# Attention's first batch set up without a phase of its own: q/k split on VectorE, stacks loaded in two halves, TensorE's other work between the natural lots

## The chip, the cores and the metric

One core of a Trainium2 chip runs the whole program. The metric is device time in microseconds (us), the median of the runs shown; lower is better.

## The reference, cut to what matters

Two layers follow each other over 16 sequences of 512 nodes with 128 features. The first is attention with relations, an encoder tail (norm, feed forward, norm), the second a graph attention encoder. Only the first layer's attention is touched:

```python
q, k = src @ Wq + bq, src @ Wk + bk
...
attn = softmax(einsum('bhid,bhjd->bhij', q, k) / sqrt(dh))
for r in range(4):
    v_r = src @ Wv[r] + bv[r]
    out += einsum('bhij,bhjd->bhid', attn * (adj == r), v_r)
attn_out = out @ Wo + bo
```

There are 8 heads of 16 features. The adjacency holds 0 and 1 only here, so the kernel runs its two-relation form (`general=False`); a form for other values is compiled behind a test and not run.

## The kernel before, in words

The program is a row of phases, each closed by a barrier of all engines, a clearing of its semaphores and a second barrier: `setup` (two identity matrices, made on GpSimd, line 869), `attention` (line 54), a test of the adjacency, the encoder tail and the graph layer. Work crosses no phase boundary.

Attention takes one batch (sequence) after the other. q and k are each written as a sum of three bf16 parts: the value rounded, the rest rounded, the rest of the rest. `part_dram` takes the parts to DRAM in one store, and twelve loads (`load_stacks`, line 212, SyncE) read them back in another order as `q_stack` and `k_stack`: six blocks of 16 rows each, [99 rows, 8 heads, 512]. One matmul over these rows gives a head's scores at nearly fp32 precision. Rows 96 to 98 of the stacks take the negated row maxima (in q) and ones (in k).

For each batch and each group of four heads there are eight **natural lots** (`natural`, line 666): a lot is two bf16 matmuls into the two banks of `nat_ps`, and VectorE takes the maximum of each bank (`take_nat`, line 480). After eight lots VectorE splits the maxima in three (`split_max`, 487), TensorE turns them (`turn_max`, 638), ScalarE and VectorE copy half each into `q_stack` (`take_max`, 359 and 503). Only then come the transposed scores (`scores`, 679), ScalarE's exponentials (`exp_pair`, 386), the mask on VectorE and GpSimd (516, 296), and the sums with v (`gather`, 693).

A steady step of one batch has eight units; the natural lots, v, q/k and masks of later batches are spread over them by hand. The work ahead of the first step is written out separately on each engine. TensorE, lines 714 to 745: `turn_x(0)`, q, k (each waits until ScalarE has emptied the bank `misc`), four projections of v (each waits for VectorE's `take_v`), two `turn_mask`, `turn_x(1)`, q and k of batch 1, then the wait for the stacks (737), eight lots, `turn_max`, two lots, scores. ScalarE, lines 393 to 409: `take_x`, `take_qk` twice, `take_rest` (second part), two mask copies, the same for batch 1, two `make_neg`, `measure_adj`, `take_max`, exponentials. GpSimd, lines 258 to 311: four memsets of `v_stat`, four casts of adj, then `split_qk` (first rest) and `split_rest` (third part) for batch 0 and for batch 1. VectorE, lines 463 to 547: the v weights' difference, `take_v` four times, the ones rows of both `k_stack`, the lots. SyncE, lines 188 to 250: nine loads (x, four for q/k, adj, three for v and the output), x of batch 1, the stacks of batch 0, adj 1, x 2, the store of the mask term (`store_neg`), the stacks of batch 1. An engine runs its list in order, so each wait holds all behind it.

At unit 3 of the first step TensorE waits for the stacks of batch 1 (line 771), and for ScalarE's copy of the maxima.

Of the kernel before, what the change touches and what calls it, by code (L numbers as in the profile page):

```python
# [12 lines left out]
P = 128  # L13
# [40 lines left out]
def attention(nc, B, x, adj, weights, attn_dram, neg_dram, part_dram, consts, general):  # L54
# [24 lines left out]
    with phase(nc) as (ctx, sems):  # L79
# [44 lines left out]
        miscb = misc[:].bitcast(BF16)  # L124

        w_in, wv_in, waits_passed = sem("w_in"), sem("wv_in"), sem("waits_passed")
        pool_waits_passed = sem("pool_waits_passed")
# [5 lines left out]
        parts_out = sem("parts_out")  # L133
        stack_loaded = sem("stack_loaded")
        v_done = sem("v_done")
# [46 lines left out]
        def _(sp):  # L182
# [6 lines left out]
            with nc.allow_non_contiguous_dma(reason="columns of biases"):  # L189
# [3 lines left out]
                sp.dma_start(bk_col[:], bk.rearrange("(p a) -> p a", a=1)).then_inc(w_in, 16)  # L193
            sp.dma_start(adj_in[:], adj[0].rearrange("(c p) j -> p c j", p=P)).then_inc(adj_loaded, 16)
            sp.dma_start(wv[:], Wv[0:NV].rearrange("r p n -> p r n")).then_inc(wv_in, 16)
            sp.dma_start(bv_rows[:], bv[0:NV].partition_broadcast(P)).then_inc(wv_in, 16)
            sp.dma_start(wo[:], Wo).then_inc(wv_in, 16)

            sp.sem_inc(attn_stored, 16)
# [12 lines left out]
            def load_stacks(n, p):  # L212
                after(parts_ready, n + 1)
                after(stack_loaded, n * 2 * len(PARTS) * 16)
                sp.dma_start(part_dram, qk_part[:]).then_inc(parts_out, 16)
                after(parts_out, (n + 1) * 16)
                if not (isinstance(n, int) and n < 2):
                    after(st_done, (n - 1) * UNITS * 2)
                for s, (pq, pk) in enumerate(PARTS):
                    for stack, part, t in ((q_stack[p], pq, 0), (k_stack[p], pk, 1)):  # L220
                        sp.dma_start(stack[s * DH:(s + 1) * DH, :, :],
                                     part_dram[:, part, t, :].rearrange("(h d) n -> d h n", d=DH)).then_inc(stack_loaded, 16)

# [32 lines left out]
        @block.gpsimd  # L256
        def _(pool):
            for p in range(2):


                nc.gpsimd.memset(v_stat[p][:, :, 0, :, :], 0.0 if general else 1.0).then_inc(v_fill, 1)
                nc.gpsimd.memset(v_stat[p][:, :, 1:, :, :], 0.0).then_inc(v_fill, 1)
# [21 lines left out]
            def split_rest(n):  # L284

                pool.wait_ge(part1_ready, n + 1)
                nc.gpsimd.tensor_tensor(qk_part[:, 2], qk_rest[:], qk_part[:, 1], ALU.subtract).then_inc(parts_ready, 1)
# [17 lines left out]
            else:  # L305
                for c in range(CH):
                    cast_adj(0, True, c)
                split_qk(0)
                split_rest(0)
            split_qk(1)  # L310
# [18 lines left out]
        @block.scalar  # L329
        def _(act):  # L330
            def take_x(n):
                act.wait_ge(x_turned, n + 1)
                nc.scalar.activation(xT[:], misc[:], ACT.Copy).then_inc(xT_ready, 1)

            def take_qk(n, t):
                act.wait_ge(qk_done, n * 2 + t + 1)
                act.wait_ge(parts_ready, n)
                act.wait_ge(parts_out, n * 16)
                for out in (qk[:, t, :], qk_part[:, 0, t, :]):
                    nc.scalar.activation(out, misc[:], ACT.Identity, bias=(bq_col, bk_col)[t][:, 0:1]).then_inc(qk_ready, 1)  # L340

            def take_rest(n):
                act.wait_ge(rest_ready, n + 1)
                nc.scalar.activation(qk_part[:, 1], qk_rest[:], ACT.Copy).then_inc(part1_ready, 1)
# [55 lines left out]
            take_qk(1, 0)  # L400
            take_qk(1, 1)
# [9 lines left out]
            def step(b, p, first=False, last=False, b2=True, b3=True):  # L411
                for u in range(UNITS):
# [14 lines left out]
                    if u == 4 and b2:  # L427
                        take_qk(b + 2, 0)
                    if u == 5 and b2:
                        take_qk(b + 2, 1)  # L430
                    if u == 6 and not last:
# [28 lines left out]
        @block.vector  # L460
        def _(dve):
            if not general:
                dve.wait_ge(wv_in, 16 * 3)
# [4 lines left out]
                dve.wait_ge(v_ready, 3)  # L468
            dve.wait_ge(v_fill, 6 if general else 4)

# [62 lines left out]
            def note_adj(n):  # L533
                dve.wait_ge(dist_ready, n + 1)
                nc.vector.tensor_tensor(consts["dist_max"][:], consts["dist_max"][:], dist_sum[:],
                                        ALU.max).then_inc(dist_used, 1)

            for c in range(CH):
                take_v(0, 0, c, True)
            for p in range(2):  # L540
                nc.vector.memset(k_stack[p][KROWS:STACK, :, :], 1.0).then_inc(stack_ones, 1)
            for k in range(NPG):
# [70 lines left out]
        def _(pe):  # L613
# [98 lines left out]


            turn_x(0)
# [12 lines left out]
            pe.wait_ge(v_ready, V0 + CH)  # L727
            for k in range(NMASK):
                if k:
                    pe.wait_ge(mask_ready, k)  # L730
                turn_mask(0, k)
            pe.wait_ge(mask_ready, NMASK)
            turn_x(1)
            project_qk(1, 0)
            pe.wait_ge(qk_ready, 6)
            project_qk(1, 1)
            pe.wait_ge(stack_loaded, 2 * len(PARTS) * 16)
            pe.wait_ge(stack_ones, 2)
# [129 lines left out]

def setup(nc, consts):

    with phase(nc) as (ctx, sems):
        zeroed, made = sems.new("zeroed"), sems.new("made")
        block = ctx.enter_context(nc.Block())

        @block.gpsimd
        def _(pool):
            for k, name in enumerate(("ident_f", "ident_b")):
                m = consts[name]
                nc.gpsimd.memset(m[:], 0.0).then_inc(zeroed, 1)
                pool.wait_ge(zeroed, k + 1)  # L880
                nc.gpsimd.affine_select(out=m[:], in_=m[:], compare_op=ALU.not_equal, fill=1.0, base=0,
                                        pattern=[[-1, P]], channel_multiplier=1).then_inc(made, 1)
            pool.wait_ge(made, 2)

# [805 lines left out]
def program(nc, inputs, out):  # L1690
# [12 lines left out]
    with ExitStack() as ctx:  # L1703
# [33 lines left out]
```

## Time and profile before

| | us |
|---|---|
| runs before: median (lowest to highest) of 3 | 1329.77 (1329.73 to 1330.39) |
| the profiled execution's own time | 1330.88 |
| its span, first to last instruction | 1329.1 |
| TensorE busy in the span | 1178.0 (89%) |
| VectorE / ScalarE / GpSimd busy | 948.8 / 757.5 / 631.5 |
| mean granted TensorE clock | 0.972 |

Busy times are of the whole span; the change lies ahead of the first scores, at 60.5 us. PE is TensorE, DVE VectorE, ACT ScalarE, POOL GpSimd, SP SyncE; PEld is TensorE's weight load. A row of the timeline gives start, duration, engine, line, operation, tiles, count, and in brackets how long the engine was idle before it and on whom it waited. A wait for several semaphores is put down to the one that came last.

### The profile page before, as it was taken

Reading aid. Unit: us, or ns where it says so; the run is one execution under the profiler, and the core shown is the slowest. Engines: PE = TensorE matmul, PEld = TensorE weight load, DVE = VectorE, ACT = ScalarE, POOL = GpSimd, SP = SyncE. Lnnn points to the kernel's source line nnn. Section 1 sums busy time; section 2 is a strip of 40 time slices with the busy share of each in tenths; the row PEclk is TensorE's granted clock in tenths of the full one; section 3 lists DMA queues with packets and bytes.
Section 4 is the critical chain, followed back from the end, with each engine's and each line's share of the span. In section 5 each row is a group of like instructions: output and inputs, shape, how many; then the busy total and the mean of one; then the engine's idle time right before and its main releaser. Section 6 shows DMA issues by size and latency. Waiting matters only on the chain. (4 is left out here: it accounts for less than half of the span.)

```text
span 1329.1 us, 23544 instructions
## 1 busy us (share of the span) xinstructions
PE 1178.0 (89%) x7244; PEld 600.5 (45%) x7244; DVE 948.8 (71%) x2170; ACT 757.5 (57%) x1129; POOL 631.5 (48%) x464
## 2 busy tenths in 40 slices
PE   5599999999999999999999929999569999999995
PEld 2133333333333333333233206777437767677674
DVE  2588888888888888888888715555267877877852
ACT  2266666667566766666665515555246756656651
POOL 4165656665566656566655425554101333233242
PEclk9999999999999999999999968999779999999998
DMA  4916526553654375347524022221322232223110
GB/s 107 151 42 114 95 95 102 95 101 93 113 87 99 82 134 87 92 89 132 87 80 59 24 76 72 82 85 64 95 80 96 76 107 87 79 95 99 60 48 25
DMA packets 88187, 115.83 MB, mean 87 GB/s; under 512 B 9664, under 2 KB 61248, under 8 KB 88128
## 3 DMA queue, kind: packets, MB, share of 16 engines
q1 hardware_dynamic: 88128, 115.12, 38.5%
q8 instruction: 28, 0.46, 0.1%
q14 instruction: 31, 0.25, 0.1%
HBM read 81.54 MB, written 33.55 MB: 87 GB/s over the span
## 5 line engine op out<-in xcount | busy, mean ns | idle before, releaser
L296 POOL TENSOR_TENSOR masked_f<-probs_f,maskT_f 128x1024 f32<-128x1024 f32 x128 | 272.5, 2129 | 277.1 <-DVE masked_f L516 110.0
L485 DVE TENSOR_REDUCE row_max_f<-nat_ps_f 128x1 f32<-128x512 f32 x512 | 327.1, 683 | 81.6 <-PE nat_ps_f L676 79.1
L390 ACT ACTIVATE probs_f<-st_ps_f 128x1024 f32<-128x1024 f32 x256 | 251.2, 1023 | 85.9 <-PE st_ps_f L689 84.6
L676 PE MATMUL nat_ps_f<-k_stack_f,q_stack_f 96*128 96x512 bf16 x512 | 169.5, 395 | 39.9 <-DVE row_max_f L485 18.0
L516 DVE TENSOR_TENSOR masked_f<-probs_f,maskT_f 128x1024 f32<-128x1024 f32 x128 | 171.9, 1343 | 5.7 <-issue 3.4
L706 PE MATMUL out_ps_f<-masked_f,v_stat_f 128*32 128x512 f32 x1024 | 141.9, 604 | 3.0 <-POOL masked_f L296 3.0
L706 PE MATMUL out_ps_f<-probs_f,v_stat_f 128*32 128x512 f32 x1024 | 137.2, 608 | 0.5
L676 PEld LDWEIGHTS nat_ps_f<-k_stack_f,q_stack_f 96*128 96x128 bf16 x512 | 40.2, 98 | 215.4 <-DVE row_max_f L485 144.3
L689 PE MATMUL st_ps_f<-q_stack_f,k_stack_f 99*128 99x512 bf16 x512 | 135.3, 383 | 0.4
L1438 ACT ACTIVATE g_E<-g_tm,g_neg_top 128x512 f32<-128x512 f32 x128 | 90.6, 710 | 25.1 <-issue 12.1
L1599 DVE SCALAR_TENSOR_TENSOR g_tm<-g_a_ps,g_col,g_a 128x512 f32<-128x512 f32 x128 | 86.8, 741 | 25.3 <-ACT g_col L1425 16.9
L277 POOL TENSOR_SCALAR adj_is_f<-adj_in_f 128x512 bf16<-128x512 int32 x64 | 95.1, 1487 | 5.0 <-DMA adj_in_f<-in_adj 5.0
L1605 DVE CUSTOM_DVE_ANT_0 g_tm<-g_tm,g_neg 128x512 f32<-128x512 f32 x128 | 80.5, 684 | 0.0
L689 PEld LDWEIGHTS st_ps_f<-q_stack_f,k_stack_f 99*128 99x128 bf16 x512 | 47.7, 98 | 61.7 <-issue 15.5
L1521 PE MATMUL g_f_ps<-g_E,g_whs 128*128 128x512 f32 x128 | 62.2, 632 | 9.2 <-POOL g_whs L1371 9.2
L1563 PE MATMUL g_y_ps<-g_w_ff,g_rT 128*128 128x128 f32 x512 | 67.7, 275 | 0.8 <-ACT g_rT L1456 0.8
L362 ACT ACTIVATE q_stack_f<-nat_ps_f 3x1024 bf16<-3x1024 bf16 x32 | 32.5, 1016 | 62.5 <-PE nat_ps_f L642 62.5
L1143 PE MATMUL t_y_ps<-t_w,t_gT 128*128 128x128 f32 x512 | 67.6, 275 | 0.0
L1532 PE MATMUL g_o_ps<-g_whs,g_E 128*128 128x128 f32 x512 | 67.6, 275 | 0.0
L1532 PEld LDWEIGHTS g_o_ps<-g_whs,g_E 128*128 128x128 f32 x512 | 63.5, 192 | 7.2 <-issue 7.2
L1554 PE MATMUL g_f_ps<-g_yT,g_w_ff 128*128 128x512 f32 x128 | 62.3, 621 | 3.1 <-ACT g_yT_b L1451 3.1
L1563 PEld LDWEIGHTS g_y_ps<-g_w_ff,g_rT 128*128 128x128 f32 x512 | 62.3, 192 | 1.6 <-ACT g_rT L1456 1.6
(140 smaller groups left out, 1903.3 us busy)
## 6 DMA issues: line engine op xcount, KB each, us to landing
adj_in_f<-in_adj SPq DMA_DIRECT2D x16, 1024.0 KB, 5.1
g_neg<-neg SPq DMA_DIRECT2D x32, 512.0 KB, 3.4
part<-qk_part_f SPq DMA_DIRECT2D x16, 768.0 KB, 3.3
q_stack_f<-part SPq DMA_DIRECT2D x96, 128.0 KB, 6.3
k_stack_f<-part SPq DMA_DIRECT2D x96, 128.0 KB, 6.9
neg<-neg_out_f SPq DMA_DIRECT2D x16, 512.0 KB, 11.0
x_in_f<-in_x SPq DMA_DIRECT2D x16, 256.0 KB, 2.8
attn<-attn_sb_f SPq DMA_DIRECT2D x16, 256.0 KB, 2.1
```

Of the source, the lines that this page charges most:

```text
L277: nc.gpsimd.tensor_scalar(adj_is[:, rows], adj_in[:, rows], value, None, op).then_inc(adj_cast, 1)
L296: nc.gpsimd.tensor_tensor(masked[:, u % 2, 2:4, :], probs[:, u % 2, 2:4, :], maskT[p][:, 0, u % CH, :].rearrange("p (a n) -> p a n", a=1). ...
L390: nc.scalar.activation(probs[:, u % 2, 2 * pair:2 * pair + 2, :], st_ps[:, 2 * pair:2 * pair + 2, :], ACT.Exp, scale=SCALE).then_inc(exp_d ...
L485: nc.vector.tensor_reduce(row_max[:, g, k // 2, c:c + 1], nat_ps[:, j, :], AX_X, ALU.max).then_inc(nat_used, 1)
L516: nc.vector.tensor_tensor(masked[:, slot, 2 * pair:2 * pair + 2, :], probs[:, u % 2, 2 * pair:2 * pair + 2, :], maskT[p][:, r, u % CH, :]. ...
L676: nc.tensor.matmul(nat_ps[:, j, :], q_stack[p][0:KROWS, h, c * P:(c + 1) * P], k_stack[p][0:KROWS, h, :], start=True, stop=True).then_inc( ...
L689: last = nc.tensor.matmul(st_ps[:, 2 * pair + i, :], k_stack[p][0:STACK, h, jc * P:(jc + 1) * P], q_stack[p][0:STACK, h, :], start=True, s ...
L706: last = nc.tensor.matmul(out_ps[32 * i:32 * i + 32, :], v_stat[p][:, jc, t, g * HPG + i, :], src[:, i, :], start=(jc == 0 and t == 0), st ...
L1438: nc.scalar.activation(E[l][:, c, :], tm[l][:, c, :], ACT.Exp, bias=neg_top[l][:, c:c + 1], accum_out=sums[l][:, c:c + 1]).then_inc(exp_do ...
L1532: nc.tensor.matmul(o_ps[:, i, :], E[1][:, c, i * P:(i + 1) * P], whs[1][:, c, :], start=(c == 0), stop=False)
L1563: nc.tensor.matmul(y_ps[:, i, :], rT[:, f, i * P:(i + 1) * P], w_ff2_sb[:, f, :], start=(f == 0), stop=False)
L1599: nc.vector.scalar_tensor_tensor(out=tm[l][:, c, :], in0=a_ps[l][:], scalar=col08[l][:, c:c + 1], in1=a02[l][:], op0=ALU.add, op1=ALU.max) ...
```

## The change: what it does

- `setup` and its phase go. GpSimd makes the identities at the head of attention's own block, and TensorE's first transposes wait for them (`made`).
- The three v and output loads and adj 0 are issued by ScalarE ahead of its other work instead of by SyncE.
- k of batch 0 is projected into a bank of `st_ps` right behind q, without waiting for ScalarE.
- The split of batch 0's q and k into parts goes from GpSimd to VectorE and is done for q and k apart (two subtractions each; ScalarE's copy in two).
- The ones rows of `k_stack` are set at the head of VectorE's list, ahead of all; batch 0's `take_v` come behind the split.
- Batch 0's stacks are loaded in 24 transfers: heads 0 to 3 with a semaphore of their own, then heads 4 to 7. The first lots wait only for the first half; lots of the second group wait for the rest.
- Masks 0 and 1 of batch 0, `turn_x(1)` and q and k of batch 1 move on TensorE behind natural lots 0, 1, 3, 5 and 7.
- ScalarE's `measure_adj(0)` goes ahead of the masks, `make_neg` ahead of batch 1's `take_rest`.

```diff
@@ scalar, ahead of all else
+            nc.scalar.dma_start(wv[:], Wv[0:NV].rearrange("r p n -> p r n")).then_inc(wv_in, 16)
+            nc.scalar.dma_start(bv_rows[:], bv[0:NV].partition_broadcast(P)).then_inc(wv_in, 16)
+            nc.scalar.dma_start(wo[:], Wo).then_inc(wv_in, 16)
+            nc.scalar.dma_start(adj_in[:], adj[0].rearrange("(c p) j -> p c j", p=P)).then_inc(adj_loaded, 16)
@@ sync: load_stacks
+                if isinstance(n, int) and n == 0:
+                    load_rows(p, slice(0, HPG), first_half_loaded)
+                    load_rows(p, slice(HPG, HEADS), stack_loaded)
+                else:
+                    load_rows(p, slice(0, HEADS), stack_loaded)
@@ gpsimd
+            if not general:
+                make_identities(nc, pool, consts, zeroed, made)
...
-                split_qk(0)
-                split_rest(0)
             split_qk(1)
             split_rest(1)
@@ scalar
             take_x(0)
-            take_qk(0, 0)
-            take_qk(0, 1)
-            take_rest(0)
+            take_qk(0, 0, misc[:])
+            take_qk(0, 1, st_ps[:, 0, :])
...
+                for t in range(2):
+                    act.wait_ge(first_rest, t + 1)
+                    nc.scalar.activation(qk_part[:, 1, t], qk_rest[:, t], ACT.Copy).then_inc(first_part1, 1)
+            if not general:
+                measure_adj(0, True)
             for k in range(NMASK):
                 take_mask(0, 0, k, True)
             take_x(1)
...
-            take_rest(1)
             if not general:
                 make_neg(0, 0, 0)
                 make_neg(0, 0, 1)
-                measure_adj(0, True)
+            take_rest(1)
             take_max(0, 0, 0)
@@ vector
+            for p in range(2):
+                nc.vector.memset(k_stack[p][KROWS:STACK, :, :], 1.0).then_inc(stack_ones, 1)
...
+                for t in range(2):
+                    dve.wait_ge(qk_ready, 2 * (t + 1))
+                    nc.vector.tensor_tensor(qk_rest[:, t], qk[:, t], qk_part[:, 0, t], ALU.subtract).then_inc(first_rest, 1)
+                for t in range(2):
+                    dve.wait_ge(first_part1, t + 1)
+                    last = nc.vector.tensor_tensor(qk_part[:, 2, t], qk_rest[:, t], qk_part[:, 1, t], ALU.subtract)
+                last.then_inc(parts_ready, 1)
             for c in range(CH):
                 take_v(0, 0, c, True)
@@ tensor
+            if not general:
+                pe.wait_ge(made, 2)
             turn_x(0)
             pe.wait_ge(w_in, 16 * 4)
             project_qk(0, 0)
+            nc.tensor.matmul(st_ps[:, 0, :], wk[:], xT[:], start=True, stop=True).then_inc(qk_done, 1)
             pe.wait_ge(qk_ready, 2)
-            project_qk(0, 1)
-            pe.wait_ge(qk_ready, 4)
...
+            pe.wait_ge(first_half_loaded, 2 * len(PARTS) * 16)
             for k in range(NPG):
                 natural(0, 0, 0, k)
+                if k == 0:
+                    pe.wait_ge(v_ready, V0 + CH)
+                    turn_mask(0, 0)
+                if k == 1:
+                    for m in range(1, NMASK):
+                        pe.wait_ge(mask_ready, m)
+                        turn_mask(0, m)
+                if k == 3:
+                    pe.wait_ge(mask_ready, NMASK)
+                    turn_x(1)
+                if k == 5:
+                    project_qk(1, 0)
+                if k == 7:
+                    pe.wait_ge(qk_ready, 6)
+                    project_qk(1, 1)
+            pe.wait_ge(stack_ones, 2)
             turn_max(0, 0)
+            pe.wait_ge(stack_loaded, 2 * len(PARTS) * 16)
             for k in range(2):
                 natural(0, 0, 1, k)
             scores(0, 0, 0, True)
@@ program
-        setup(nc, consts)
         attention(nc, B, x, adj, attention_weights, attn_dram, neg_dram, part_dram, consts, general=False)
```

## Rows read from the trace of the kernel before

**Rows 1.** Stretches: length, busy us of PE, PEld, DVE, ACT, POOL, PEclk, DMA share, GB/s.
```profile
22.00:44.00 22.00, 8.40 (x27) 3.42 (x27) 7.79 (x4) 10.01 (x12) 5.43 (x3) 1.00 0.80 113
90.00:150.00 60.00, 55.47 (x371) 19.43 (x367) 49.42 (x77) 40.27 (x48) 36.32 (x19) 1.00 0.40 82
```

**Rows 2.** Timeline, first 24 us: start us, us, engine line op.
```profile
0.72 0.20 POOL L879 MEMSET ident_f<- 128x128 f32 x1 [0.29 <-POOLq L1727]
3.27 1.28 ACT L333 ACT_TABLE_LOAD   x1 [3.27 <-PEq L51]
6.16 1.11 PE L618 MATMUL misc_f<-ident_f,x_in_f 128*128 128x128 f32 x4 [6.16 <-DMA x_in_f<-in_x]
7.31 0.60 ACT L333 ACTIVATE xT_f<-misc_f 128x512 f32<-128x512 f32 x1 [2.75 <-PE misc_f L618]
10.14 0.69 ACT L340 ACTIVATE qk_f<-misc_f,bq_col_f 128x512 f32<-128x512 f32 x1 [2.23 <-PE misc_f L623]
...
11.46 2.07 PE L623 MATMUL misc_f<-xT_f,wk_f 128*128 128x512 f32 x2 [1.35 <-ACT qk_part_f L340]
17.78 2.12 POOL L282 TENSOR_TENSOR qk_rest_f<-qk_f,qk_part_f 128x1024 f32<-128x1024 f32 x1
...
23.36 0.33 SPq L215 DMA_DIRECT2D part<-qk_part_f  x1
```

**Rows 3.** Timeline 20 to 44 us: ones rows, a mask's turning, the first stacks' twelve loads.
```profile
22.80 3.47 DVE L541 MEMSET k_stack_f<- 3x4096 bf16 x1 [0.91 <-issue]
24.10 1.03 PE L634 MATMUL misc_f<-ident_b,adj_is_f 128*128 128x128 bf16 x8 [1.12 <-ACT maskT_f L350]
26.68 0.32 SPq L221 DMA_DIRECT2D q_stack_f<-part  x1
31.78 0.43 SPq L221 DMA_DIRECT2D k_stack_f<-part  x1
42.52 1.03 PE L676 MATMUL nat_ps_f<-k_stack_f,q_stack_f 96*128 96x512 bf16 x2 [8.96 <-DMA k_stack_f<-part]
```

**Rows 4.** DMA busy tenths, 40 slices of 26 to 44 us.
```profile
DMA  0002899999999999999999999999999971000095
```

**Rows 5.** Timeline: the natural lots, the maxima, the first scores, the clock.
```profile
43.16 11.04 DVE L485 TENSOR_REDUCE row_max_f<-nat_ps_f 128x1 f32<-128x512 f32 x16 [12.61 <-PE nat_ps_f L676]
48.09 1.21 PE L676 MATMUL nat_ps_f<-k_stack_f,q_stack_f 96*128 96x512 bf16 x2 [0.19 <-DVE row_max_f L485]
55.13 1.87 PE L642 MATMUL nat_ps_f<-ident_b,max_part_f 128*3 128x128 bf16 x16 [1.65 <-DVE max_part_f L500]
57.03 1.02 ACT L362 ACTIVATE q_stack_f<-nat_ps_f 3x1024 bf16<-3x1024 bf16 x1 [15.11 <-PE nat_ps_f L642]
60.50 1.91 PE L689 MATMUL st_ps_f<-q_stack_f,k_stack_f 99*128 99x512 bf16 x4
66.47 0.78 PE L676 MATMUL nat_ps_f<-k_stack_f,q_stack_f 96*128 96x512 bf16 x2
```

**Rows 6.** Timeline 200 to 206 us: VectorE's two-input multiply beside GpSimd's cast.
```profile
202.22 1.49 POOL L277 TENSOR_SCALAR adj_is_f<-adj_in_f 128x512 bf16<-128x512 int32 x1
202.87 1.21 DVE L516 TENSOR_TENSOR masked_f<-probs_f,maskT_f 128x1024 f32<-128x1024 f32 x1
```

**Rows 7.** Timeline 228 to 234 us: the same multiply beside GpSimd's subtraction.
```profile
229.40 2.14 POOL L282 TENSOR_TENSOR qk_rest_f<-qk_f,qk_part_f 128x1024 f32<-128x1024 f32 x1 [1.17 <-ACT qk_part_f L340]
230.97 1.65 DVE L516 TENSOR_TENSOR masked_f<-probs_f,maskT_f 128x1024 f32<-128x1024 f32 x1
```

**Rows 8.** Timeline: batch 1's second part, its store, first load, first use.
```profile
37.08 1.06 ACT L344 ACTIVATE qk_part_f<-qk_rest_f 128x1024 bf16<-128x1024 f32 x1 [2.23 <-POOL qk_rest_f L282]
43.69 0.40 SPq L215 DMA_DIRECT2D part<-qk_part_f  x1
52.88 0.32 SPq L221 DMA_DIRECT2D q_stack_f<-part  x1
80.06 0.59 PE L676 MATMUL nat_ps_f<-k_stack_f,q_stack_f 96*128 96x512 bf16 x2 [0.29 <-ACT q_stack_f L362]
```

More of the change, by code:

```diff
@@ L124, in attention @@
         miscb = misc[:].bitcast(BF16)
+        zeroed, made = sem("zeroed"), sem("made")
+        first_rest, first_part1 = sem("first_rest"), sem("first_part1")
         w_in, wv_in, waits_passed = sem("w_in"), sem("wv_in"), sem("waits_passed")
@@ L133, in attention @@
         parts_out = sem("parts_out")
-        stack_loaded = sem("stack_loaded")
+        stack_loaded, first_half_loaded = sem("stack_loaded"), sem("first_half_loaded")
         v_done = sem("v_done")
@@ L193, in _ @@
                 sp.dma_start(bk_col[:], bk.rearrange("(p a) -> p a", a=1)).then_inc(w_in, 16)
[L194 to L197, printed above, removed]
             sp.sem_inc(attn_stored, 16)
@@ L218, in load_stacks, with load_rows @@
                     after(st_done, (n - 1) * UNITS * 2)
+                if isinstance(n, int) and n == 0:
[3 more added lines that the diff above has]
+                    load_rows(p, slice(0, HEADS), stack_loaded)
+            def load_rows(p, heads, loaded):
                 for s, (pq, pk) in enumerate(PARTS):
                     for stack, part, t in ((q_stack[p], pq, 0), (k_stack[p], pk, 1)):
-                        sp.dma_start(stack[s * DH:(s + 1) * DH, :, :],
-                                     part_dram[:, part, t, :].rearrange("(h d) n -> d h n", d=DH)).then_inc(stack_loaded, 16)
+                        sp.dma_start(stack[s * DH:(s + 1) * DH, heads, :],
+                                     part_dram[:, part, t, :].rearrange("(h d) n -> d h n", d=DH)[:, heads, :]).then_inc(loaded, 16)
             def store_neg(n):
@@ L284, in split_rest @@
             def split_rest(n):
-                pool.wait_ge(part1_ready, n + 1)
+                pool.wait_ge(part1_ready, n + (1 if general else 0))
                 nc.gpsimd.tensor_tensor(qk_part[:, 2], qk_rest[:], qk_part[:, 1], ALU.subtract).then_inc(parts_ready, 1)
@@ L333, in take_x, with take_qk @@
                 nc.scalar.activation(xT[:], misc[:], ACT.Copy).then_inc(xT_ready, 1)
-            def take_qk(n, t):
+            def take_qk(n, t, src):
                 act.wait_ge(qk_done, n * 2 + t + 1)
@@ L393, in _ @@
             take_x(0)
-            take_qk(0, 0)
-            take_qk(0, 1)
-            take_rest(0)
+            take_qk(0, 0, misc[:])
+            take_qk(0, 1, st_ps[:, 0, :])
+            if general:
+                take_rest(0)
+            else:
+                for t in range(2):
[3 more added lines that the diff above has]
+                measure_adj(0, True)
             for k in range(NMASK):
@@ L399, in _ @@
             take_x(1)
-            take_qk(1, 0)
-            take_qk(1, 1)
-            take_rest(1)
+            take_qk(1, 0, misc[:])
+            take_qk(1, 1, misc[:])
             if not general:
@@ L427, in step @@
                     if u == 4 and b2:
-                        take_qk(b + 2, 0)
+                        take_qk(b + 2, 0, misc[:])
                     if u == 5 and b2:
-                        take_qk(b + 2, 1)
+                        take_qk(b + 2, 1, misc[:])
                     if u == 6 and not last:
@@ L468, in _ @@
                 dve.wait_ge(v_ready, 3)
-            dve.wait_ge(v_fill, 6 if general else 4)
             def take_v(n, p, c, first=False):
@@ L536, in note_adj @@
                                         ALU.max).then_inc(dist_used, 1)
+            if not general:
[6 more added lines that the diff above has]
+                last.then_inc(parts_ready, 1)
+            dve.wait_ge(v_fill, 6 if general else 4)
             for c in range(CH):
                 take_v(0, 0, c, True)
-            for p in range(2):
-                nc.vector.memset(k_stack[p][KROWS:STACK, :, :], 1.0).then_inc(stack_ones, 1)
             for k in range(NPG):
@@ L711, in _ @@
             V0 = 0 if general else 3
+            if not general:
+                pe.wait_ge(made, 2)
             turn_x(0)
@@ L726, in _ @@
                 project_v(0, c)
[L727 to L738, printed above, removed]
+            pe.wait_ge(first_half_loaded, 2 * len(PARTS) * 16)
             for k in range(NPG):
                 natural(0, 0, 0, k)
+                if k == 0:
[14 more added lines that the diff above has]
+            pe.wait_ge(stack_ones, 2)
             turn_max(0, 0)
+            pe.wait_ge(stack_loaded, 2 * len(PARTS) * 16)
             for k in range(2):
@@ L866, in _, with make_identities @@
             project_out(B - 1)
[L869 to L883, printed above, removed]
+def make_identities(nc, pool, consts, zeroed, made):
+    for k, name in enumerate(("ident_f", "ident_b")):
+        m = consts[name]
+        nc.gpsimd.memset(m[:], 0.0).then_inc(zeroed, 1)
+        pool.wait_ge(zeroed, k + 1)
+        nc.gpsimd.affine_select(out=m[:], in_=m[:], compare_op=ALU.not_equal, fill=1.0, base=0,
+                                pattern=[[-1, P]], channel_multiplier=1).then_inc(made, 1)
 def feed_forward_loads(sp, w1_sb, w2_sb, w1, w2, loaded):
```

4 lines of the change are left out of this document (2 added, 2 removed).

## The prediction

> **What bounds the kernel now.** The page's own chain of waits covers only the last stage, so it does not tell what the head of the program costs. I read the stretches first. From 90 to 150 us TensorE is busy 55.5 of 60 us: a steady step is TensorE's, and its short waits are on work of the same step, so whatever moves the first scores moves every later step, and the stages behind, by as much. From 22 to 44 us TensorE is busy 8.4 of 22 [rows 1]. The timeline then shows what it waits for. Attention's block opens at 3.27 us, behind a barrier, while GpSimd had begun the identities at 0.72 [rows 2]. q's bank is full just before 10.14, but the subtraction that splits q and k starts at 17.78, on GpSimd, behind four casts; the parts go to DRAM at 23.36 [rows 2]. The twelve stack loads are issued from 26.68 on, and TensorE's first natural lot starts at 42.52, after 8.96 us idle on them [rows 3]. The DMA engines are full from about 28.0 to 40.7 [rows 4], so that wait is one of transfer, not of issue. Then VectorE sets the pace: 16 maxima in 11.04 us, a lot every 1.39, TensorE idle 0.19 in each; the first scores come at 60.50 [rows 5]. All 60 us are one chain: x, q/k, split, DRAM and back, lots, maxima, scores. I price the change on it, on the old time axis.
>
> **The start.** Without the setup phase attention's block can open where setup's did, at 0.72: 2.55 us sooner [rows 2], between nothing and all of it. I take all, as the barrier's end is what the opening waits for. The identities are made within the 2.9 us that x needs to arrive (3.27 to 6.16) [rows 2]. ScalarE now issues four loads first: at the 0.46 us between stack loads (5.1 for eleven steps) [rows 3] and 1.28 for its table [rows 2] it is free 3.1 us after opening, and x is turned after 4.0 [rows 2]: hidden. Those loads run beside x and the q/k weights instead of behind them. Lower bound nothing, upper 1.4 (x's 2.9 us half as long again); I take 0.4, nearer nothing, as the bytes are the same. **Net -2.15.**
>
> **The split.** k's matmul follows q's at 10.1 without ScalarE's copies between: 2.07 more, 12.2. The two copies took 1.3 (10.14 until k's matmul could start at 11.46) [rows 2]: 13.5. VectorE has no 512-column subtraction in the trace; its 1024-column two-input operation takes 1.21 [rows 6], so between 0.6 (half) and 1.06 (half of GpSimd's 2.12 [rows 2]); I take 0.68, VectorE's own row being the nearer. ScalarE's copy of 512 columns is 0.60 [rows 2]. Rest, copy, rest: 0.68 + 0.60 + 0.68, with 0.1 between, gives 15.55; the store follows at 15.7 instead of 23.36. **-7.65.** q's half runs beside k's. VectorE must first set the ones rows, two of 3.47 with 0.9 before each [rows 3], and v's difference, about 0.6: from 0.72 that ends at 10.1, or 12.65 on the old axis; q's rest is then done by 13.35, just ahead of k's at 13.5. With that cover gone each us late counts in full. The four v projections fall behind the split, into the 13 us until the lots; at most a q projection and a subtraction each, 4 x 2.75, they fit.
>
> Here a lock could speak against the move: VectorE's subtractions run while GpSimd casts adj. The row says no: a two-input multiply started inside a cast and took its ordinary 1.21 [rows 6]. Beside GpSimd's own two-input subtraction the same multiply took 1.65 [rows 7]. So I take nothing. The Trainium skill, page "SBUF — State Buffer", section "Who interferes with whom", states that a VectorE instruction with two SBUF inputs and a GpSimd instruction that reads SBUF exclude each other, the later waiting for the earlier. Rows 7 agree; rows 6 do not.
>
> **The halves.** From the first load's issue to the first lot it is 15.84 us [rows 3], of which 12.7 are transfer [rows 4]. Half the bytes: 9.5, or **-6.35**. Bounds: nothing, if a half-size load costs as much as a whole one; -7.1 if only issue counts (5.1 to the twelfth, then 3.6 of lead, one transfer and landing). I take the bytes, because the engines were full. The second half lands some 6 us after the first, long before its first use behind the lots. SyncE issues 24 instead of 12 loads, 5.6 us more; behind them stand adj 1 and x 2, wanted much later.
>
> **What no longer hides.** Before, masks, x 1 and batch 1's q and k ran while the stacks came. Now they stand between lots. A lot leaves TensorE 0.19 free [rows 5], plus what the next bank's reader allows. Stepping through two banks: mask 0 (1.03 [rows 3]) delays the next lot 0.55, mask 1 0.75 (its bank waits for ScalarE), x 1 (1.11 [rows 2]) 0.85, q (2.07) 1.8. **+3.95**, from about 0.9 at the upper clock to 5.3, all of it laid bare.
>
> Behind the last lot: before, VectorE's split of the maxima left a gap of 1.65, the turning took 1.87, ScalarE's `take_max` began 3.55 after the last lot [rows 5]. Now k of batch 1 comes first (2.07), then ScalarE's copies (1.3), GpSimd's subtraction (2.15), ScalarE's `take_rest` (1.0 until the next may start): `take_max` stands behind all that in ScalarE's list, at 6.55. **+3.0**, against 0.4 if ScalarE were free; its list excludes that. Lots of the second group and scores wait for it.
>
> **Sum.** -2.15 - 7.65 - 6.35 + 3.95 + 3.0 = -9.2. The profiled execution's 1330.88 becomes 1321.7; it stood 1.11 above the median, so the median 1329.77 becomes 1320.6.
>
> **Rivals.**
> - *A half load costs a whole one* (many more transfers, the same wait): +6.35, 1327.0. For it: the first load's data come only 1.3 us after issue, so each transfer has a fixed part. Against: full engines [rows 4]. The Trainium skill, page "DMA: Bandwidth & Descriptors", section "Rules for kernel authors", advises joining small transfers, as under 64 KB one pays mostly overhead. Chance 0.09.
> - *The lock holds for casts too*: two subtractions on the path wait for up to a cast of 1.49 [rows 6] each, +3.0, 1323.6. Against it rows 6. The Trainium skill's page "SBUF — State Buffer", as told above, would have it so. Chance 0.07.
> - *Batch 1's stacks are late at unit 3.* From `take_max`'s start: third part, store and 3.3 us to the first load (as 23.36 to 26.68), then 15.84: landed at +21.6. First use was 19.56 after the first scores [rows 5, 8], which are +3.5: +23.0. Margin 1.4. Before, the store needed 9.2 us (43.69 to 52.88) behind adj, x and the mask term [rows 8]; if the mask term now alone did as much, 4.5 are lost: 1325.1. Chance 0.10.
> - *TensorE's clock rises during the lots.* The granted clock column reads 1.00 throughout [rows 1], but a lot's pair takes 1.03 at 42.52 and 0.59 at 80.06 [rows 3, 8]: the lower level, 1.2 of 2.4 GHz, until about 66.4, six gapless us after the first scores [rows 5]. Denser lots might raise it sooner: the inserted work shrinks, -4, 1316.6. Against: it stayed low through all the lots of before. Chance 0.11.
> - *The opening gives nothing*, the block starting as late as before: 1323.2. Chance 0.02.
> - *Slower: the clock stays low in the first step.* `take_max` now leaves TensorE a longer pause ahead of the first scores. Work at the lower level takes twice as long, so a rise more than 18 us later than the 6 of before eats the 9.2; 25 us later gives 1333. Against: the stretch behind the first scores is unchanged and gapless. Chance 0.03.
>
> **How the numbers follow.** The forecast itself has 0.55 (1317 to 1324 by its bounds); halves as wholes together with late stacks, 1331.5, has 0.03. A measurement tells 0.2% (2.7 us) from no change. Faster: 0.55 + 0.07 + 0.10 + 0.11 + 0.02 and two thirds of the first rival, 0.91; within it the rest of that rival and the double case, 0.06; slower 0.03. The range reaches from the early clock with the best loads, 1313.5, to the first rival, 1327.0.
>
> **What would show it.** In the changed profile: x's load issued near 0.7; the parts' store near 13.2; first lot near 26, not 32; lots spread over some 15 us with the inserted work between; ScalarE's `take_max` directly behind `take_rest`; first scores near 51.3; no wait on stacks at unit 3; from there the old distances. A first lot after 30, a VectorE subtraction above 1 us, or a step of other length would make it wrong.

## The result, and the profile after

| | before | after |
|---|---|---|
| median of 5 runs, us (lowest to highest) | 1329.73 (1326.11 to 1330.39) | 1320.62 (1319.63 to 1323.21) |
| the profiled execution, us (its span) | 1330.88 (1329.1) | 1322.50 (1320.7) |
| mean granted TensorE clock | 0.972 | 0.957 |

The change takes 9.11 us off the median: a ratio of 0.9943, with a 95% interval of 0.9925 to 0.9961. The profiled pair differs by 8.38. Of that, 7.88 are there at the first scores (60.50 before, 52.62 after) and 7.87 at the first use of batch 1's stacks (80.06 and 72.19); the last 0.5 comes in later stages.

The timeline of the changed kernel from its start to the first lot, which answers to [rows 2, 3]:

```profile
0.73 0.44 SPq L190 DMA_DIRECT2D x_in_f<-in_x  x1
2.30 0.46 ACTq L338 DMA_DIRECT2D adj_in_f<-in_adj  x1
2.71 0.43 SPq L195 DMA_DIRECT2D bk_col_f<-in_L_gnn_bk  x1
4.42 1.09 PE L641 MATMUL misc_f<-ident_f,x_in_f 128*128 128x128 f32 x4 [4.42 <-DMA x_in_f<-in_x]
10.15 2.07 PE L646 MATMUL misc_f<-xT_f,wq_f 128*128 128x512 f32 x2 [4.64 <-DMA bk_col_f<-in_L_gnn_bk]
...
13.64 0.91 DVE L557 TENSOR_TENSOR qk_rest_f<-qk_f,qk_part_f 128x512 f32<-128x512 f32 x1 [3.60 <-ACT qk_part_f L349]
15.27 0.73 DVE L557 TENSOR_TENSOR qk_rest_f<-qk_f,qk_part_f 128x512 f32<-128x512 f32 x1 [0.72 <-ACT qk_part_f L349]
15.92 1.69 DVE L560 TENSOR_TENSOR qk_part_f<-qk_rest_f,qk_part_f 128x512 bf16<-128x512 f32 x2
17.78 0.33 SPq L212 DMA_DIRECT2D part<-qk_part_f  x1
21.11 0.33 SPq L225 DMA_DIRECT2D q_stack_f<-part  x1
30.02 1.03 PE L699 MATMUL nat_ps_f<-k_stack_f,q_stack_f 96*128 96x512 bf16 x2 [7.32 <-DMA k_stack_f<-part]
```

x is asked for 2.54 us sooner and turned 1.74 sooner. Then TensorE idles 4.64 us, and the last thing to arrive is the smallest, the column `bk_col`: q's matmul starts at 10.15, **later** than before, where it started at 8.05, right behind ScalarE's copy of x:

```profile
8.05 2.05 PE L623 MATMUL misc_f<-xT_f,wq_f 128*128 128x512 f32 x2 [0.78 <-ACT xT_f L333]
```

From there the chain is faster: 7.63 us to the store, 8.91 from the first stack load to the first lot.

The issues of the first 13 us, of the kernel before (first fence) and the changed one: what, engine and operation, count, size, median us from issue to landing.

```profile
adj_in_f<-in_adj SPq DMA_DIRECT2D x1, 1024.0 KB, 6.0
bk_col_f<-in_L_gnn_bk SPq DMA_DIRECT2D x1, 0.5 KB, 2.4
```

```profile
adj_in_f<-in_adj ACTq DMA_DIRECT2D x1, 1024.0 KB, 9.4
bk_col_f<-in_L_gnn_bk SPq DMA_DIRECT2D x1, 0.5 KB, 7.4
```

Half a KB takes 7.4 us in place of 2.4. The timeline again, lots to first scores [rows 5]:

```profile
30.66 1.29 DVE L501 TENSOR_REDUCE row_max_f<-nat_ps_f 128x1 f32<-128x512 f32 x2 [7.50 <-PE nat_ps_f L699]
32.37 1.29 DVE L501 TENSOR_REDUCE row_max_f<-nat_ps_f 128x1 f32<-128x512 f32 x2 [0.42 <-PE nat_ps_f L699]
34.52 2.68 DVE L501 TENSOR_REDUCE row_max_f<-nat_ps_f 128x1 f32<-128x512 f32 x4 [0.86 <-PE nat_ps_f L699]
37.79 2.68 DVE L501 TENSOR_REDUCE row_max_f<-nat_ps_f 128x1 f32<-128x512 f32 x4 [0.58 <-PE nat_ps_f L699]
39.54 1.91 PE L646 MATMUL misc_f<-xT_f,wq_f 128*128 128x512 f32 x2
41.92 2.48 DVE L501 TENSOR_REDUCE row_max_f<-nat_ps_f 128x1 f32<-128x512 f32 x4 [1.44 <-PE nat_ps_f L699]
43.49 1.02 PE L646 MATMUL misc_f<-xT_f,wk_f 128*128 128x512 f32 x2
45.41 1.05 PE L665 MATMUL nat_ps_f<-ident_b,max_part_f 128*3 128x128 bf16 x16 [0.90 <-DVE max_part_f L516]
48.06 1.06 ACT L353 ACTIVATE qk_part_f<-qk_rest_f 128x1024 bf16<-128x1024 f32 x1 [0.35 <-POOL qk_rest_f L288]
49.14 1.02 ACT L371 ACTIVATE q_stack_f<-nat_ps_f 3x1024 bf16<-3x1024 bf16 x1
50.25 1.01 PE L699 MATMUL nat_ps_f<-k_stack_f,q_stack_f 96*128 96x512 bf16 x2 [3.79 <-ACT q_stack_f L371]
52.62 1.91 PE L712 MATMUL st_ps_f<-q_stack_f,k_stack_f 99*128 99x512 bf16 x4
54.83 0.32 SPq L225 DMA_DIRECT2D q_stack_f<-part  x1
72.19 0.59 PE L699 MATMUL nat_ps_f<-k_stack_f,q_stack_f 96*128 96x512 bf16 x2 [0.29 <-ACT q_stack_f L371]
```

The starts of VectorE's maxima show the inserted work: a lot is 1.39 us [rows 5], two are 2.78, and what is above that is +0.32 for mask 0 (30.66 to 32.37), +0.76 for mask 1, +0.49 for x 1, +1.35 for q, together +2.92. `take_max` stands directly behind `take_rest`, as forecast, and TensorE's 3.79 us of idleness wait for it. The last row shows no wait on batch 1's stacks. The same matmul of q or k takes 1.91 at 39.54 and 1.02 at 43.49: TensorE is at its lower level (1.2 GHz) for the one and at the upper (2.4) for the other, and low again at 50.25.

### The profile page after: what moved, and what is told of

It is laid out like the page before. It is cut to its first block and busy times, and to the rows that moved or that the text cites. A ratio compares the mean times of both kernels' runs of the same rounds, so it can differ in the third digit from the quotient of the medians.

```text
span 1320.7 us, 23523 instructions
## 1 busy us (share of the span) xinstructions
PE 1172.9 (89%) x7244; PEld 600.4 (45%) x7244; DVE 953.1 (72%) x2174; ACT 758.1 (57%) x1130; POOL 628.1 (48%) x462
## 5 line engine op out<-in xcount | busy, mean ns | idle before, releaser
L1165 PEld LDWEIGHTS t_y_ps<-t_w,t_gT 128*128 128x128 f32 x512 | 62.4, 192 | 0.5 <-issue 0.5
```

Of the source, the lines that this page charges most:

```text
L1165: nc.tensor.matmul(y_ps[p][:, c, :], gT[p][:, f, c * P:(c + 1) * P], w2_sb[:, f, :], start=(f == 0), stop=False)
```

## Experiments

What the result left open: what held up the column; what each part of the change is worth; and whether the work between the lots and behind them has to be there. Each diff is against the changed kernel, and q's start, the store, the first lot and the first scores are times in its own profile, to be set beside 10.15, 17.78, 30.02 and 52.62. Single totals of a kernel differ by a few us (1319.63 to 1323.21 for the changed one), so experiments with one run are read by these times. The runs are called e1 (experiment 1), e2 (2), e13 and e15 (3), e3 (4), e4 (5), e5 (6), e6 (7), e7 (8), e11 and e14 (9).

**1. adj from SyncE, behind the columns.**

```diff
@@ scalar
-            nc.scalar.dma_start(adj_in[:], ...)
@@ sync, behind bk_col
+            sp.dma_start(adj_in[:], ...)
```

> Of the changed kernel only the load of adj 0 goes back to SyncE, behind the bias columns; the v and output loads stay on ScalarE. In the changed kernel q's matmul starts at 10.15, 4.6 us idle on the k bias column, which needed 7.4 us to land. Theory A (adj's 1 MB on a second queue is served between the small columns of the first): the columns land by 5.5, q's matmul starts near 5.9, the parts' store near 13.7, the first scores near 48.4, the time falls by about 4.2. Rival B (any load on ScalarE's queue, or the early opening itself, delays them): q's matmul stays at 9 or later and the time within 1 us. Rival C (VectorE's ones rows, done at 10.0, become the bound): q's matmul at 5.9, but the store not before 15 and the gain under 3.

Measured: `bk_col` landed in 3.5 us, q started at 6.35 with no wait on a column, the store went at 13.91, first lot 26.08, first scores 48.69. Median 1320.03 against 1331.52 before on that chip: 0.9916 (0.9898 to 0.9934). The 3.93 us at the first scores are clear; in the medians they are within the intervals. adj's load is what delays the column; whether by its place or by its queue was still open.

**2. Columns ahead of the weights, adj left on ScalarE.**

```diff
@@ sync, ahead of bq_col
-                sp.dma_start(wq[:], Wq).then_inc(w_in, 16)
-                sp.dma_start(wk[:], Wk).then_inc(w_in, 16)
@@ sync, behind bk_col
+                sp.dma_start(wq[:], Wq).then_inc(w_in, 16)
+                sp.dma_start(wk[:], Wk).then_inc(w_in, 16)
```

> Of the changed kernel only SyncE's order: the two bias columns ahead of the two weight matrices; adj stays on ScalarE. Theory A1 (only the columns, 128 pieces of 4 bytes each, are held up by adj): q's matmul starts near 5.9 to 6.5, first scores near 48.5. Rival A2 (whatever SyncE issues after adj has begun is held up, the weights too): q's matmul starts between 7.5 and 10, first scores 50 to 52.6.

Measured: the columns landed in 3.3 and 3.1 us, but now `wk` took 5.7, and q waited 2.81 us for it, until 8.43. First scores 50.73, total 1320.94. So it is not the columns as such: with adj on ScalarE's queue, what SyncE issues beside or behind adj's start is held up.

**3. adj behind everything that q needs, or all loads from SyncE in the old order.**

```diff
@@ e13, sync
             load_x(1)
+            sp.dma_start(adj_in[:], ...)
@@ e15, sync, behind bk_col (nothing is loaded by ScalarE)
+            sp.dma_start(adj_in[:], ...)
+            sp.dma_start(wv[:], ...)
+            sp.dma_start(bv_rows[:], ...)
+            sp.dma_start(wo[:], ...)
```

> Of the changed kernel only the load of adj 0: SyncE issues it behind the load of x 1, so none of its bytes are on their way while the q/k weights and bias columns land; the v and output loads stay on ScalarE. With adj on SyncE right behind the columns q's matmul started at 6.35 in one run and at 8.91 in another, so its place behind them was not enough. Theory (adj's bytes, on whichever queue, hold up the columns that are not through yet): q's matmul near 5.8 to 6.4, no idle time of TensorE on the columns above 1.2. Rival (the v and output loads on the second queue hold them up): q's matmul at 8 or later again.

> Of the changed kernel only the queue of the first loads: all nine on SyncE in the order of the kernel before (x, q/k weights, columns, adj, v, output). Theory of one queue (served in order, nothing overtakes the columns): q's matmul 4.8 us after the opening as before, at 5.5; VectorE's difference of the v weights, which waits for the last of them, at about 10. Rival (the early opening itself, not the queues, makes the first loads slower): q's matmul later than 6.5.

Measured with adj late: columns 3.0 and 3.0, q at 6.54, store 13.93, first scores 47.76, total 1318.14. With all on SyncE: columns 2.3 and 2.5, q at 5.70, but the v and output loads now take 5.2 to 5.4 us, VectorE's difference of the v weights ends at 10.6, and its first subtraction starts only at 10.76; store 14.25, first scores 49.76, total 1320.55. e15 differs from e1 only in the queue of the three v and output loads: on ScalarE's queue they cost q 0.65 us (6.35 against 5.70) and save 0.99 between q and the store (7.56 against 8.55). The first lot starts at 26.08 in both.

Here is e1's load order a second time, in a kernel that differs from it only behind the split (e11 below), then e13 and e15, as issues of the first 13 us:

```profile
adj_in_f<-in_adj SPq DMA_DIRECT2D x1, 1024.0 KB, 8.2
bk_col_f<-in_L_gnn_bk SPq DMA_DIRECT2D x1, 0.5 KB, 6.2
```

```profile
bk_col_f<-in_L_gnn_bk SPq DMA_DIRECT2D x1, 0.5 KB, 3.0
```

```profile
bk_col_f<-in_L_gnn_bk SPq DMA_DIRECT2D x1, 0.5 KB, 2.5
```

The same order that gave 3.5 us in e1 gave 6.2 in e11, with q at 8.91. With the v loads on ScalarE's queue, being ahead of adj in SyncE's queue is therefore no sure protection while adj is issued 0.5 us behind; adj at 6.29, over 3 us behind the columns, was one in both runs that have it (e13, and e14 with 2.9). With all loads on SyncE, as before and in e15, adj stands just as close behind and the column lands in 2.4 and 2.5. So far as these runs show, the delay comes with adj's load, and, where adj is behind the column on the same queue, only with other loads on a second queue as well; how the two act together was not tested further. The plain reading after e1, that adj only had to leave ScalarE's queue, fell. The Trainium skill, page "DMA: Bandwidth & Descriptors", section "Issuing engines are not separate DMA queues", says that transfers started by different engines run on the same 16 engines and interleave; these runs agree in that adj held up SyncE's column from ScalarE's queue.

**4. GpSimd's casts wait until VectorE's split is done.**

```diff
@@ gpsimd
+                pool.wait_ge(parts_ready, 1)
                 for c in range(CH):
                     cast_adj(0, True, c)
```

> Of the changed kernel only GpSimd's four casts of adj 0, which now wait until VectorE has finished the split of batch 0 (a wait added on GpSimd; the casts then end near 23.5, ahead of their first reader near 30). In the changed kernel VectorE's four subtractions of 512 columns beside the casts took 0.91, 0.73, 0.92 and 0.68. Theory (part of the casts' time keeps VectorE out): all four take 0.68 or less, and from q's matmul to the parts' store it is 7.2 instead of 7.63. Rival (a subtraction of this size simply takes 0.7 to 0.9): unchanged, 7.6.

The timeline of this run, the split and the store:

```profile
12.83 0.69 DVE L558 TENSOR_TENSOR qk_rest_f<-qk_f,qk_part_f 128x512 f32<-128x512 f32 x1 [2.79 <-ACT qk_part_f L350]
14.46 0.69 DVE L558 TENSOR_TENSOR qk_rest_f<-qk_f,qk_part_f 128x512 f32<-128x512 f32 x1 [0.94 <-ACT qk_part_f L350]
15.07 1.47 DVE L561 TENSOR_TENSOR qk_part_f<-qk_rest_f,qk_part_f 128x512 bf16<-128x512 f32 x2
16.71 0.33 SPq L212 DMA_DIRECT2D part<-qk_part_f  x1
```

Without casts beside them the subtractions take 0.69, 0.69 and 1.47 a pair, against 0.91, 0.73 and 1.69; q to store 7.37 against 7.63. Not all of that goes with the casts: in e6, e7 and e11 the first two subtractions also ran beside casts and took 0.69 each; only the pair took longer there, 1.70, and q to store 7.59. The casts thus cost the step 0.22 to 0.26 us. First scores 52.54, total 1323.42: nothing gained, as q had also started sooner here (9.34) and the clock stayed low in the lots (k's matmul 1.91).

**5. The halves undone.** One set of twelve loads; lots wait for it.

```diff
-                    load_rows(p, slice(0, HPG), first_half_loaded)
-                    load_rows(p, slice(HPG, HEADS), stack_loaded)
+                    load_rows(p, slice(0, HEADS), stack_loaded)
@@ tensor
-            pe.wait_ge(first_half_loaded, 2 * len(PARTS) * 16)
+            pe.wait_ge(stack_loaded, 2 * len(PARTS) * 16)
```

> Of the changed kernel only the halves are undone: batch 0's stacks come in twelve whole loads, and the first lots wait for all of them. Theory (the wait for the first lots goes with the bytes): from the first load's issue to the first lot 15.8 instead of 8.91, first scores near 59.5, time up by 6.9. Rival (part of the gain came from other traffic being out of the way, adj and x 1 having landed long before): 13 to 14.5, time up by 4 to 5.5.

Measured: 15.67 us from the first load (20.46) to the first lot (36.13) against 8.91; first scores 58.74; total 1332.54, and 1331.52 is what the kernel before took on that chip. The halves are worth 6.76 us at the first lot. The DMA's busy tenths over 20 to 38 us, whole loads first, then the changed kernel's halves:

```profile
DMA  0005799999999999999999999999999999999996
```

```profile
DMA  9000245445556899999999999999999999979999
```

With whole loads the engines are full some 2 us behind the first issue. With halves they are four to six tenths busy from 22.2 to 25.8: the 64 KB loads are issued 0.47 us apart, the engines keep up with them, and the lot starts 3.85 us behind the twelfth issue (26.17).

**6. The split on GpSimd, ahead of its casts**, in one piece, with ScalarE's copies as before.

```diff
@@ gpsimd, ahead of the casts
+                split_qk(0)
+                pool.wait_ge(part1_ready, 1)
+                nc.gpsimd.tensor_tensor(qk_part[:, 2], qk_rest[:], qk_part[:, 1], ALU.subtract).then_inc(parts_ready, 1)
@@ scalar
+            take_rest(0)
-                for t in range(2):
-                    act.wait_ge(first_rest, t + 1)
...
@@ vector
-                for t in range(2):
-                    dve.wait_ge(qk_ready, 2 * (t + 1))
...
```

> Of the changed kernel the split of batch 0 goes back to GpSimd and to one piece for q and k together, but ahead of the casts of adj 0 instead of behind them. It separates the two halves of the step on the split: the place in the queue (casts ahead, k's matmul behind ScalarE's copies) and the engine with its halves. From GpSimd's first subtraction to the store it took 5.58 in the kernel before (17.78 to 23.36), in the changed kernel 2.54 from the last copy of k to the store. Theory (engine and halves are worth about 3 of the 7.65, the place the rest): from q's matmul to the store 10.7 instead of 7.63, first scores 3.05 later measured from q's matmul (45.5 instead of 42.5). Rival (the place in the queue is nearly all): under 8.6, less than 1 later.

Measured: q to store 10.74 against 7.63 in the change and 15.31 before; first scores 55.72, total 1324.83. Of the 7.68 us that the split gained, 4.57 come from no longer standing behind the casts (and from k following q without copies between), 3.11 from VectorE and from taking q and k apart. From q to the first scores it is 46.59, beyond the 45.5 expected: k's matmul of batch 1 took 1.91 here and 1.02 in the change, and first lot to first scores is 1.07 longer.

**7. Masks and x 1 turned ahead of the first lot**, where TensorE waits.

```diff
@@ tensor
+            pe.wait_ge(v_ready, V0 + CH)
+            turn_mask(0, 0)
+            for m in range(1, NMASK):
+                pe.wait_ge(mask_ready, m)
+                turn_mask(0, m)
+            pe.wait_ge(mask_ready, NMASK)
+            turn_x(1)
             pe.wait_ge(first_half_loaded, 2 * len(PARTS) * 16)
@@ behind lots 0, 1 and 3
-                    turn_mask(0, 0)
-                        turn_mask(0, m)
-                    turn_x(1)
```

> Of the changed kernel the two maskings and x 1 on TensorE go ahead of the first natural lot, into the 7.3 us that it waits for the first half of the stacks; q and k of batch 1 stay behind lots 5 and 7. In the changed kernel the three added 0.29, 0.76 and 0.46 between lots. Theory (inserted work counts, whatever the clock does): from the first lot to the first scores 21.1 instead of 22.6. Rival (with them gone the clock rises later, and k of batch 1 behind the last lot takes 2.07 instead of 1.02, its lot's neighbours longer): 22 to 22.6, no gain.

The timeline of this run: two of the first lots, k of batch 1, the turned maxima, the first scores.

```profile
28.66 1.04 PE L699 MATMUL nat_ps_f<-k_stack_f,q_stack_f 96*128 96x512 bf16 x2 [0.94 <-DMA k_stack_f<-part]
31.45 1.21 PE L699 MATMUL nat_ps_f<-k_stack_f,q_stack_f 96*128 96x512 bf16 x2 [0.19 <-DVE row_max_f L501]
40.76 1.91 PE L646 MATMUL misc_f<-xT_f,wk_f 128*128 128x512 f32 x2
42.71 1.53 PE L665 MATMUL nat_ps_f<-ident_b,max_part_f 128*3 128x128 bf16 x16
50.78 1.91 PE L712 MATMUL st_ps_f<-q_stack_f,k_stack_f 99*128 99x512 bf16 x4
```

The work fits into the wait (0.94 us of it are left) and the lots run 1.39 apart, yet first lot to first scores is 22.12 against 22.60: of the 1.5 us expected, 0.5 came. k's matmul and the turning are at the lower level here, which costs 1.4 more than in the change. Total 1319.35.

**8. ScalarE copies the maxima first**, then batch 1's second part, then the mask term.

```diff
@@ scalar
+            take_max(0, 0, 0)
+            take_rest(1)
             make_neg(0, 0, 0)
             make_neg(0, 0, 1)
-            take_rest(1)
-            take_max(0, 0, 0)
```

> Of the changed kernel ScalarE's order behind q and k of batch 1: the copy of the maxima first, then batch 1's second part, then the two mask terms. Theory (the copy waits for nothing but its place in the list): it starts at the turning's end, 2.6 us sooner, and from the first lot to the first scores it is 20.0 instead of 22.6. At unit 3 of the first step batch 1's stacks, whose split is no earlier, then come about 1 us late: TensorE waits there on the loads, and of the 2.6 about 1.5 is left. Rival (the margin at unit 3 is larger): no wait there, all of 2.6 kept.

The timeline of this run: scores, mask term, parts of batch 1, their first load, their first use.

```profile
49.82 1.91 PE L712 MATMUL st_ps_f<-q_stack_f,k_stack_f 99*128 99x512 bf16 x4
51.50 0.36 SPq L230 DMA_DIRECT2D neg<-neg_out_f  x1
52.05 1.12 SPq L212 DMA_DIRECT2D part<-qk_part_f  x1
56.81 0.32 SPq L225 DMA_DIRECT2D q_stack_f<-part  x1
72.38 0.60 PE L699 MATMUL nat_ps_f<-k_stack_f,q_stack_f 96*128 96x512 bf16 x2 [3.39 <-DMA k_stack_f<-part]
```

First lot to first scores falls to 20.47, but unit 3 now waits 3.39 us for batch 1's stacks, and first lot to that use is 43.03 against 42.17: all is given back. Total 1323.63. The mask term's store stands right ahead of the parts' store on SyncE, and store to first load is 4.76 us against 3.35 in the change; that the one causes the other was not tested by itself.

**9. Both at once.** e11: e1's loads; masks, x 1 and q of batch 1 ahead of the first lot, k of batch 1 behind lot 2, so that batch 1's parts are ready long before the maxima. e14: the same with adj late.

```diff
@@ tensor, e11 and e14, beside edit 7
+            project_qk(1, 0)
             pe.wait_ge(first_half_loaded, 2 * len(PARTS) * 16)
...
-                if k == 5: project_qk(1, 0)
-                if k == 7: project_qk(1, 1)
+                if k == 2: project_qk(1, 1)
```

> The changed kernel with adj 0 on SyncE behind the bias columns, and on TensorE the two maskings, x 1 and q of batch 1 ahead of the first lot, k of batch 1 behind lot 2, so that batch 1's split is done before the maxima are turned. Theory (each cost found so far is one of order): q's matmul near 6.4, first lot near 27 (q of batch 1 ends just after the first half has landed), from the first lot to the first scores 19.8 (10.34 for the lots, 1.8 for k, 7.65 behind), first scores near 46.9 instead of 52.6, no wait on stacks at unit 3. Rival (something else on ScalarE or GpSimd takes the place of the second part): first scores 48.5 or later, as with adj moved alone.

> The changed kernel with adj 0 issued by SyncE behind x 1 and with TensorE's order of the run before (maskings, x 1 and q of batch 1 ahead of the first lot, k of batch 1 behind lot 2). There, with q's matmul at 8.91, the first lot started 12.9 behind the parts' store and the first scores 17.75 behind the first lot. Theory: q's matmul near 6.3, store near 13.9, first lot near 26.8, first scores near 44.5 (46 if the clock rises later), against 52.6 in the changed kernel and 60.5 before; time some 15 us under the kernel before, ratio 0.988. Rival (as the start moves up, VectorE's ones rows, done at 10.0, and adj's later landing set the end of the split or of the masks): first scores 47 or later.

The timeline of e14, the first lot, the copy of the maxima, the first scores, the first use of batch 1's stacks:

```profile
27.21 1.06 PE L699 MATMUL nat_ps_f<-k_stack_f,q_stack_f 96*128 96x512 bf16 x2
40.89 1.87 PE L665 MATMUL nat_ps_f<-ident_b,max_part_f 128*3 128x128 bf16 x16 [1.75 <-DVE max_part_f L516]
42.80 1.02 ACT L371 ACTIVATE q_stack_f<-nat_ps_f 3x1024 bf16<-3x1024 bf16 x1 [5.26 <-PE nat_ps_f L665]
46.28 1.91 PE L712 MATMUL st_ps_f<-q_stack_f,k_stack_f 99*128 99x512 bf16 x4
65.75 0.59 PE L699 MATMUL nat_ps_f<-k_stack_f,q_stack_f 96*128 96x512 bf16 x2 [0.29 <-ACT q_stack_f L371]
```

`take_max` now runs as soon as the maxima are turned, and batch 1's stacks are in time. e11: first scores 47.14, 17.75 behind its first lot, total 1315.55. e14: first scores 46.28, **median 1314.64** (1313.81 to 1319.73, 6 runs) against 1330.90 before on that chip: 0.9885 (0.9866 to 0.9904). Its first lot to first scores is 19.07, not e11's 17.75: k of batch 1 took 1.91 here and 1.02 in e11. It is faster than both kernels, as its interval lies below the change's (0.9925 to 0.9961) too.

## Why the prediction came out as it did

The total was close, 1320.62 for a forecast of 1320.6, but not because the steps were: the start missed by 4.25 one way, four other terms by 2.95 in all the other way, so that on the profiled pair the first scores moved by 7.88, not 9.2; of the rest, 0.5 came in later stages, and the medians lie 0.7 further apart than the profiles. That the total met the forecast so closely is luck.

| term | forecast | measured |
|---|---|---|
| start, to q's matmul | -2.15 | +2.10 |
| split, q's matmul to the store | -7.65 | -7.68 |
| halves, first load to first lot | -6.35 | -6.93 |
| work between the lots | +3.95 | +2.92 |
| behind the lots, to `take_max` | +3.0 | +1.69 |
| first scores (the rest of the steps differ by 0.01 each) | -9.2 | -7.88 |

The work between the lots is measured to the start of VectorE's maxima of the lot behind q, the tail from there to `take_max`.

- **The start failed.** The opening came, -2.54 at x's load. The step that was wrong is the contention of the loads, "I take 0.4, nearer nothing, as the bytes are the same", with an upper bound of 1.4 from x alone. It cost 4.65: the bound priced a larger load stretched, and x itself lost 0.80, inside it; what arrived last was a half-KB column behind a megabyte. Five other runs with the same order of first loads (e3 to e7) have q's matmul at 9.13 to 9.69, so this term is +1.08 to +2.10, and the change's profile is at its high end. By the prediction's own sign, a first lot after 30, it was wrong: 30.02. Experiments 1 to 3 show that adj's load does it; with adj issued late the step is -1.51 (6.54 against 8.05). Left open: why the same order gave 3.5 us once and 6.2 once, with the v loads on the second queue.
- **The split** was sized right. The lock rival, of up to 1.49 a subtraction, was wrong, and so, by a little, was "I take nothing": the casts cost 0.22 to 0.26 on the path (experiment 4). The Trainium skill's rule, page "SBUF — State Buffer", section "Who interferes with whom", that the later one waits for the earlier, would make it the rest of a cast of 1.5 us each time; 0.22, 0.04 and 0.22 (for a pair), and nothing for the first two in e6, e7 and e11, are far less, and the measurement decides.
- **The halves** gave 0.58 more than half the bytes. The first twelve are paced by their issue, so the value lies near the issue bound of -7.1. The rival that a half costs a whole falls with experiment 5. The Trainium skill's advice to join small transfers, as under 64 KB one pays mostly overhead (page "DMA: Bandwidth & Descriptors", section "Rules for kernel authors"), has its limit just at these halves of 64 KB; joining them cost 6.76 us at the first lot in e4.
- **The inserted work** was mis-sized, 1.03 too high: mask 0 delays the next lot by 0.32 instead of 0.55, x 1 by 0.49 instead of 0.85, q by 1.35 instead of 1.8; mask 1 is as forecast. All of it ran at the lower clock (q's 1.91), so the clock is not why; more of it fits beside VectorE's reading than stepping through two banks gave, which no run here tests by itself.
- **The tail** was 1.31 too high. Its order was right, but the rival of a clock that rises in the lots (0.11) came true in part: k's matmul took 1.02 instead of 2.07, 1.05 of the 1.31. In e3, e5 and e15, with the same order on TensorE, it took 1.91 and the way from first lot to first scores was 1.07 to 1.08 longer; in e1, e2, e4 and e13 it took 1.02. So this term is not one number but two.
- **Batch 1's stacks.** Their loads start at 54.83; at e7's 15.57 from first load to use they are in at 70.4, 1.8 ahead of 72.19. The forecast margin was 1.4, and experiment 8 shows the rival in action once `take_max` comes sooner.
- **Clock low in the first step**: no. First scores to first use of batch 1 took 19.57 after 19.56.

## What to carry to other kernels

A small load that gates the first matmul can be held up by a bulk load issued beside it: over 3 us of lead protected it here (e13, e14), half a us did with all loads on one queue (before, e15) and did not always with loads on a second queue too (e1, e11). Look in the view of issues for a tiny transfer with a long landing time. When a load's first half is all that the next work needs, a semaphore of its own for that half can be worth nearly half the wait (here 6.76 of 15.67 us). And work that leaves an engine's critical stretch should be put into the wait ahead of it, with its whole chain (here batch 1's q, k, parts and stacks): moved alone, it shifted the wait to the next unit.

## What was unexpected in the hardware

- A 0.5 KB column took 2.4 to 7.4 us to land, by when a 1 MB load was issued beside it and from which queues; one and the same order gave 3.5 and 6.2.
- TensorE's level changed inside the lots in some runs and not in others of the same order, worth about 1 us each way: first lot to first scores took 22.60 in the change, 23.67 in e3 and e5, 23.68 in e15, and 21.74 in e13, where x 1 ran at the upper level between the lots. The granted clock also reads differently: 1.00 up to 90 us in before [rows 1], though its matmuls ran at the lower level in the lots, while the changed kernel's stretches show that level from 18 us on (from 10 to 18 us they too read 1.00, though q's matmul took 2.07). Length, busy us of PE, PEld, DVE, ACT, POOL, PEclk, DMA share and GB/s, changed kernel:

```profile
18.00:30.00 12.00, 3.66 (x6) 1.50 (x6) 1.27 (x3) 0.56 (x2) 0.00 (x0) 0.50 0.71 151
30.00:52.00 22.00, 15.24 (x59) 6.25 (x59) 12.76 (x23) 9.14 (x11) 4.25 (x2) 0.66 0.52 108
60.00:90.00 30.00, 28.38 (x187) 9.29 (x180) 25.01 (x39) 18.08 (x21) 18.41 (x11) 1.00 0.50 78
```

A level is therefore read off the duration of a known matmul here, not off that column alone.
